# Third norm, loading and edge setup of a graph attention network merged into one stage, its transfers issued together

### Which function is being tuned?

```python
def _layernorm(x, axis=-1, eps=1e-05):
    m = jnp.mean(x, axis=axis, keepdims=True)
    v = jnp.var(x, axis=axis, keepdims=True)
    return (x - m) / jnp.sqrt(v + eps)

def _gat_conv(h_in, src, dst, eattr, W, a_src, a_dst, We, a_e, b, n_nodes):
    h = h_in @ W
    alpha_src = h @ a_src
    alpha_dst = h @ a_dst
    alpha_e = eattr @ We @ a_e                       # eattr: (103125, 16), plus its mean for the loops
    alpha = alpha_src[src] + alpha_dst[dst] + alpha_e
    alpha = jax.nn.leaky_relu(alpha, NEG_SLOPE)
    m = jax.ops.segment_max(alpha, dst, num_segments=n_nodes)
    ea = jnp.exp(alpha - m[dst])
    denom = jax.ops.segment_sum(ea, dst, num_segments=n_nodes)
    return jax.ops.segment_sum(h[src] * (ea / denom[dst])[:, None], dst, num_segments=n_nodes) + b

x = _layernorm(x + sage(x))
x = _layernorm(x + gated(x))
x = _layernorm(x + gcn(x))                           # the third norm
x = _layernorm(x + (gat3(relu(gat2(relu(gat1(x))))) + x))
```

### What was edited?

The third norm, the loading stage and the setup become one stage that begins after the adjacency's memory is given back. SyncE issues the weights first and then the edge lists; ScalarE issues all six attribute transfers, each into a buffer of its own, before the norm's squares. VectorE centres the blocks, then builds the edge weights, then does the reciprocals of the norm, then the edge lists. TensorE's attribute products stand ahead of the products for the scans, and `hi_hot` ahead of the copies of the link rows.

```diff
-    norm("norm2", None)
     early.close()
...
-    attr_landed = [sem(f"attr_landed{k}") for k in range(2)]
+    attr_landed = [sem(f"attr_landed{k}") for k in range(6)]
...
-        attr = stack.enter_context(nc.sbuf_tensor("attr", [P, 2, PART, P], F32))
+        attr = st("attr", [P, 6, PART, P])
+        norm_temp = st("norm_temp", [P, 4, 512])
...
         @block.sync
+            for k, w in weights.items():
+                sp.dma_start(w[:], t[k]).then_inc(weights_landed, 16)
+            for to, of in ((own_sl[:], t["src_sl"]), (src_cl[:], t["src_cl"]), (dst_sl[:], t["dst_sl"]),
+                           (before_sl[:], t["dst_before"]), (after_sl[:], t["dst_after"]), (hi_k[:], d_hi),
+                           (passes_i[:], d_passes)):
+                sp.dma_start(to, of).then_inc(landed, 16)
...
+            sp.wait_ge(normed, NB)
+            sp.dma_start(d_xT, xT[:]).then_inc(x_kept, 16)
...
         @block.vector
+            nc.vector.memset(zeros, 0.0).then_inc(zeroed, 1)
+            for b, (lo, n) in enumerate(BLOCKS):
+                dve.wait_ge(mean_done, b + 1)
+                nc.vector.tensor_tensor(xT[:, lo:lo + n], xT[:, lo:lo + n], psum[:, b, 0:n], ALU.subtract
+                                        ).then_inc(centred, 1)
+            dve.wait_ge(weights_landed, 16 * len(weights))
             for l, (din, dout) in enumerate(LAYERS):
                 last = nc.vector.tensor_copy(
                     we_rep[0:dout, l, :, :], weights[f"w_eT{l}"][:, None, :].to_broadcast([dout, GR, EDIM]))
...
+            for b, (lo, n) in enumerate(BLOCKS):
+                std = norm_temp[:, 2 + b % 2, 0:n]
+                dve.wait_ge(rooted, b + 1)
+                chain.link(nc.vector.reciprocal(std, std))
+                nc.vector.tensor_tensor(xT[:, lo:lo + n], xT[:, lo:lo + n], std, ALU.mult).then_inc(normed, 1)
+            dve.wait_ge(landed, 16 * 7)
...
+            nc.vector.tensor_tensor(hi_hot[:], iota_row[:, None, 0:NT].to_broadcast([P, CH, NT]),
+                                    hi_k[:, :, None].to_broadcast([P, CH, NT]), ALU.is_equal).then_inc(dv, 1)
             for n in range(4):
                 dve.wait_ge(mm, n + 1)
...
-            nc.vector.tensor_tensor(hi_hot[:], iota_row[:, None, 0:NT].to_broadcast([P, CH, NT]),
-                                    hi_k[:, :, None].to_broadcast([P, CH, NT]), ALU.is_equal).then_inc(dv, 1)
             for j in range(6):
                 dve.wait_ge(edge_mm, len(LAYERS) + j + 1)
...
         @block.tensor
+            for b, (lo, n) in enumerate(BLOCKS):
+                nc.tensor.matmul(psum[:, b, 0:n], lhsT=mean_m[:], rhs=xT[:, lo:lo + n],
+                                 start=True, stop=True).then_inc(mean_done, 1)
+            for b, (lo, n) in enumerate(BLOCKS):
+                pe.wait_ge(squared, b + 1)
+                nc.tensor.matmul(psum[:, b, 0:n], lhsT=mean_m[:], rhs=norm_temp[:, b % 2, 0:n],
+                                 start=True, stop=True).then_inc(var_done, 1)
             pe.wait_ge(edge_dv, 1)
...
+            pe.wait_ge(edge_dv, 2)
+            for j in range(6):
+                pe.wait_ge(attr_landed[j], 16)
+                pe.wait_ge(rooted, j + 1)
+                for c in range(PART):
+                    last = nc.tensor.matmul(
+                        psum[:, j, c * len(LAYERS) * GR:(c + 1) * len(LAYERS) * GR], lhsT=attr[:, j, c, :],
+                        rhs=we_ae[:].rearrange("p l g -> p (l g)"), start=True, stop=True)
+                last.then_inc(edge_mm, 1)
             pe.wait_ge(dv, 1)
...
             for s in range(2):
                 prefix_pe(pe, scan_sems, s)
-            pe.wait_ge(edge_dv, 2)
-            for j in range(6):
-                pe.wait_ge(attr_landed[j % 2], 16 * (j // 2 + 1))
...
         @block.scalar
             for j in range(6):
-                if j >= 2:
-                    act.wait_ge(edge_mm, len(LAYERS) + j - 1)
-                act.dma_start(attr[:, j % 2, :, :], t["attr"][:, j * PART:(j + 1) * PART, :]
-                             ).then_inc(attr_landed[j % 2], 16)
+                act.dma_start(attr[:, j, :, :], t["attr"][:, j * PART:(j + 1) * PART, :]).then_inc(attr_landed[j], 16)
+            for b, (lo, n) in enumerate(BLOCKS):
+                act.wait_ge(centred, b + 1)
+                if b >= 2:
+                    act.wait_ge(var_done, b - 1)
+                nc.scalar.activation(norm_temp[:, b % 2, 0:n], xT[:, lo:lo + n], ACT.Square).then_inc(squared, 1)
+            for b, (lo, n) in enumerate(BLOCKS):
+                act.wait_ge(var_done, b + 1)
+                if b >= 2:
+                    act.wait_ge(normed, b - 1)
+                nc.scalar.activation(norm_temp[:, 2 + b % 2, 0:n], psum[:, b, 0:n], ACT.Sqrt,
+                                     bias=eps_col[:]).then_inc(rooted, 1)
```

More of the change, by code:

```diff
@@ L914, in gnn_kernel @@
     iota_row = sb("iota_row", [P, P])
[L915 to L973, removed]
@@ L977, in phase_sems @@
-    def phase_sems(name):
-        return (sem(name + "_mm"), sem(name + "_dv"), sem(name + "_chain"), sem(name + "_stored"),
-                {k: sem(f"{name}_{k}") for k in ("gate", "sq", "std", "nodes")})
     GROUPS = [(g, min(P, CH - g)) for g in range(0, CH, P)]
@@ L1045, in gnn_kernel @@
     end_phase()
-    mm, dv, ch, stored, ac = phase_sems("gat_setup")
+    mm, dv, ch = sem("gat_mm"), sem("gat_dv"), sem("gat_chain")
     edge_mm, edge_dv = sem("edge_mm"), sem("edge_dv")
-    attr_landed = [sem(f"attr_landed{k}") for k in range(2)]
-    masked = sem("attr_masked")
+    attr_landed = [sem(f"attr_landed{k}") for k in range(6)]
+    masked, iota_made = sem("attr_masked"), sem("iota_made")
+    weights_landed, landed, bias_landed = sem("gat_weights"), sem("gat_edges_landed"), sem("bias_landed")
+    wxx_zeroed, zeroed, cleared = sem("wxx_zeroed"), sem("gat_zeroed"), sem("gat_cleared")
+    lo_ready, lo_stored = sem("lo_ready"), sem("lo_stored")
+    mean_done, centred, squared, var_done, rooted, normed = (
+        sem("norm2_" + k) for k in ("mean", "centred", "squared", "var", "rooted", "normed"))
     GR = P // EDIM
@@ L1052, in gnn_kernel @@
     PART = COLS // 6
+    HOPS, ROWS = 7, 6
     with ExitStack() as stack, nc.Block() as block:
-        attr = stack.enter_context(nc.sbuf_tensor("attr", [P, 2, PART, P], F32))
[L1055 to L1065, removed]
@@ L1066, in gnn_kernel, with st @@
-        loops = stack.enter_context(nc.sbuf_tensor("loops", [P, CH], F32))
+        def st(name, shape, dt=F32):
+            return stack.enter_context(nc.sbuf_tensor(name, shape, dt))
+        attr = st("attr", [P, 6, PART, P])
+        we_rep = st("we_rep", [P, len(LAYERS), GR, EDIM])
+        own = st("own", [P, GR])
+        we_ae = st("we_ae", [P, len(LAYERS), GR])
+        sums = st("sums", [P, len(LAYERS)])
+        dst_sl = st("dst_sl", [P, CH], I32)
+        before_sl = st("before_sl", [P, CH], I32)
@@ L1067, in gnn_kernel @@
+        after_sl = st("after_sl", [P, CH], I32)
+        hi_f = st("gat_hi_f", [P, CH])[:]
+        same_next = st("same_next", [P, CH], BF16)
+        last_of = st("last_of", [P, CH], BF16)
+        own_sl = st("own_sl", [P, CH], I32)
+        loops = st("loops", [P, CH])
+        lo_sl = st("lo_sl", [P, CH], I32)
+        lo_bf = st("lo_bf", [P, CH], BF16)
+        src_cl = st("gat_src_cl", [P, CH], I32)
+        norm_temp = st("norm_temp", [P, 4, 512])
         zeros = acc[:, 0, 0:CH + 1]
-        landed = sem("gat_edges_landed")
@@ L1069, in gnn_kernel @@
-        zeroed = sem("gat_zeroed")
-        cleared = sem("gat_cleared")
         @block.sync
         def _(sp):
-            for to, of in ((dst_sl, "dst_sl"), (before_sl, "dst_before"), (after_sl, "dst_after"),
-                           (own_sl, "src_sl")):
-                sp.dma_start(to[:], t[of]).then_inc(landed, 16)
+            for k, w in weights.items():
[4 more added lines that the diff above has]
+                sp.dma_start(to, of).then_inc(landed, 16)
@@ L1077, in _ @@
+            sp.dma_start(w_last[0:WIDE, :], t["w_gat2"]).then_inc(bias_landed, 16)
+            sp.dma_start(w_last[WIDE:WIDE + 1, :], t["b_gat2"].rearrange("c a -> a c")).then_inc(bias_landed, 16)
+            sp.dma_start(b_row[0:1, 0:WIDE], t["b_gat0"].rearrange("c a -> a c")).then_inc(bias_landed, 16)
+            sp.wait_ge(wxx_zeroed, 1)
+            sp.dma_start(wxx[1][WIDE:WIDE + 1, 0:WIDE], t["b_gat1"].rearrange("c a -> a c")
+                         ).then_inc(bias_landed, 16)
             sp.wait_ge(zeroed, 1)
@@ L1078, in _ @@
             sp.dma_start(e_first.rearrange("(p n) one -> p (n one)", p=P), zeros).then_inc(cleared, 16)
+            sp.wait_ge(normed, NB)
+            sp.dma_start(d_xT, xT[:]).then_inc(x_kept, 16)
+            sp.wait_ge(lo_ready, 1)
+            sp.dma_start(e_lo.rearrange("(p n) -> p n", p=P), lo_bf[:]).then_inc(lo_stored, 16)
+            sp.wait_ge(lo_stored, 16)
+            sp.wait_ge(bias_landed, 16 * 4)
```

(57 more changed lines are left out.)

### Where does the old version spend its time?

One profiled execution on the slowest core, in us unless ns is written; L12 is line 12 of the kernel. 1 busy time (PEld: TensorE's weight loads), 2 busy tenths in 40 slices (PEclk: granted clock), 3 DMA queues, 4 the chain that ended last, 5 costly groups with the idle time before them and its releaser, 6 DMA issues. The chain is left out here.

```text
span 2395.7 us, 52225 instructions
## 1 busy us (share of the span) xinstructions
PE 1763.4 (74%) x18592; PEld 1296.1 (54%) x18592; DVE 1620.8 (68%) x5021; ACT 865.5 (36%) x1784; POOL 926.5 (39%) x853
## 2 busy tenths in 40 slices
PE   3777789768857807666599985738999666399996
PEld 1333444333323307555488864627888555288875
DVE  7999711431152258288888865888889488788974
ACT  6444300111121100100577741007787200378761
POOL 2000000000010000277477746746777277177760
PEclk9999999888978955555799995559999755699997
DMA  1323400000000032288244426944444188244430
GB/s 71 115 111 113 143 1 0 1 1 0 0 0 1 1 125 75 65 271 254 82 119 120 123 56 166 301 141 116 120 125 116 56 262 258 92 119 126 120 88 27
DMA packets 130722, 244.36 MB, mean 102 GB/s; under 512 B 35519, under 2 KB 47982, under 8 KB 129390
## 3 DMA queue, kind: packets, MB, share of 16 engines
q1 hardware_dynamic: 86046, 176.81, 23.2%
q0 software_dynamic: 25440, 45.06, 7.6%
q10 hardware_dynamic: 19056, 20.23, 2.9%
HBM read 203.55 MB, written 38.46 MB: 101 GB/s over the span
## 5 line engine op out<-in xcount | busy, mean ns | idle before, releaser
L1348 POOL DMA_INDIRECT sum_ring<-h_tab,gather_row x504 | 563.2, 1118 | 255.9 <-issue 151.7
L1738 PE MATMUL psum<-sum_table,nodes 128*81 128x240 f32 x1800 | 419.8, 367 | 0.0
L1776 PE MATMUL psum<-sum_key_hot,sum_lo_coef 128*128 128x200 bf16 x3456 | 384.5, 260 | 28.5 <-DVE sum_key_hot L1494 14.3
L1776 PEld LDWEIGHTS psum<-sum_key_hot,sum_lo_coef 128*128 128x128 f16 x3456 | 330.5, 114 | 75.5 <-DVE sum_key_hot L1494 21.8
L1694 PE MATMUL psum<-as_parts,sum_table 128*128 128x25 bf16 x7344 | 231.4, 183 | 156.0 <-DVE sum_table L1393 156.0
L1484 DVE TENSOR_TENSOR sum_lo_coef<-sum_lo_hot,coef 128x512 f16<-128x512 f16 x864 | 324.0, 415 | 0.1
L1494 DVE TENSOR_SCALAR sum_key_hot<-iota_key,scan_b 128x200 bf16<-128x200 bf16 x1296 | 303.7, 296 | 18.3 <-PE psum L1776 16.4
L1694 PEld LDWEIGHTS psum<-as_parts,sum_table 128*128 128x128 bf16 x7344 | 211.7, 104 | 176.0 <-issue 176.0
L1668 ACT ACTIVATE sum_table<-psum 128x500 f32<-128x500 f32 x432 | 251.3, 582 | 143.5 <-PE psum L1776 129.9
L1738 PEld LDWEIGHTS psum<-sum_table,nodes 128*81 128x81 f32 x1800 | 251.1, 151 | 59.1
L1348 POOL DMA_INDIRECT xT<-h_tab,gather_row x216 | 242.4, 1122 | 65.9 <-issue 65.6
(11 more groups left out here) (330 smaller groups left out, 2019.1 us busy)
## 6 DMA issues: line engine op xcount, KB each, us to landing
sum_table<-e_lo SPq DMA_DIRECT2D x204, 384.0 KB
sum_lo_hot<-d_lo SPq DMA_DIRECT2D x216, 256.0 KB
d_lo<-adj_lo_hot SPq DMA_DIRECT2D x102, 256.0 KB
sum_ring<-h_tab,gather_row POOLq DMA_INDIRECT x504
attr<-in_attr ACTq DMA_DIRECT2D x6, 1088.0 KB
h_tab<-sum_table ACTq DMA_DIRECT2D x3, 1525.0 KB
xT<-h_tab,gather_row POOLq DMA_INDIRECT x216
d_xT<-xT SPq DMA_DIRECT2D x1, 1600.0 KB, 6.1
```

Source lines behind the costliest of these rows:

```text
L1348: nc.gpsimd.indirect_dma_start(out=ring(p % SLOTS)[:, k, :], out_offset=None, in_=h_tab, in_offset=bass.IndirectOffsetOnAxis(ap=at, axis=0 ...
L1738: last = nc.tensor.matmul(psum[0:WIDE + 1, OUT_BANK + b % 2, 0:BATCH * REG], lhsT=nodes[:, h, 0:WIDE + 1], rhs=table[:, b % 2, h].rearrang ...
L1776: last = nc.tensor.matmul(to[:, :, at:at + WIN], lhsT=lo_coef[:, c % COEF_RING, part, :, k], rhs=key_hot[:, c % SUM_KEY_RING, k].rearrange ...
```

### What were the times without the change?

| what | before |
|---|---|
| median of 3 runs | 2416.57 us (2414.91 to 2420.88) |
| profiled execution | 2397.39 us, span 2395.7 us |
| mean granted TensorE clock | 0.817 |
| busy: PE, DVE, ACT, POOL | 1763.4, 1620.8, 865.5, 926.5 us |
| last operation of the third graph layer ends | 822.0 us |
| last VectorE operation of the setup ends | 964.8 us |

### What happened to the run time?

Run time went down by 0.89%.

The changed kernel takes 2398.07 us in the median of four runs (2392.60 to 2400.62), the kernel before 2418.73 us on the same chip (2414.91 to 2422.75). The ratio is 0.9911, with a 95% interval from 0.9886 to 0.9937: faster by about 21 us, 11 us less than forecast and just above the upper end of the range. The profiled execution took 2392.60 us with a span of 2390.9 us.

What follows compares the result with a forecast made beforehand. VectorE was taken to bound the stretch between graph convolution and first attention layer. Waits removed, 30.5 us, plus 1 us from moved edge work gave about 32 us saved: 2385 us predicted, between 2377 and 2396.

Steps and rivals of the forecast that it cites:

- What bounds the stretch: From the graph convolution's end at 822 us to the first attention layer at 965 us, VectorE's ordered work and waits set the end.
- The waits that go, 30.5 us: VectorE before the first attention layer: waits of 12.2 (loads), 7.4 (edge lists), 2.5 (barrier) and 8.4 us (attribute products) vanish.
- The edge work in the gap of 5.0 us: About 4 us of VectorE's weight work moves into the norm's 5.0 us wait for ScalarE; late weights leave about 1 us gain.
- ScalarE's six issues are hardly felt: ScalarE issues six attribute transfers before the norm's squares, at almost no cost, since TensorE's means hold the squares back anyway.
- The way to the other side: TensorE idles some 45 us before the first attention layer, the clock recovers later, costing 39 us: 2424 us; slower had chance 0.03.

### Why was the prediction right in its direction and wrong in its size?

**What bounds the stretch: right.** VectorE was said to set the end between the third graph layer and the first attention layer. It does so in both kernels. This stretch, from the end of the graph layer's last VectorE operation to the attention layer's first transfer, is "the stage" below. After the change VectorE's waits from 847.7 us to its last operation at 941.0 add up to some 3.5 us.

**The waits that go, 30.5 us: right.** The 12.2 us for the loads, 7.4 for the edge lists, 2.5 at the barrier between loading and setup, and 8.4 for the last attribute products are all absent after the change; 0.8 us of a second barrier goes with them. The attribute products were through at 891.4 us, and VectorE came to the copies at 931.1. This needed the new order of products: with the attribute products put back behind the scans, and the mask of node tiles behind the self loops, the wait of 8.4 us was there again, and the stage was 10.1 us longer.

**The edge work in the gap of 5.0 us, with the weights "a few us late" and a gain of about 1 us: this is the step that failed.** VectorE's edge work on the weights, 4.6 us with its waits and the clearing behind it (876.6 to 881.2 us), did leave its old place. But VectorE waited 15.4 us for the weights ahead of it, with the roots of two blocks ready since 833.2 us, and the norm's reciprocals began 27.1 us after the graph layer's end and not 12.0. The prediction counted the issues of the weights, at 0.43 us each, and had no row for how long they take to land beside the attributes. The term is 4.6 - 15.1, a loss of 10.5 us where 1 us of gain was forecast. Then 31.3 - 10.5 = 20.8 us. The stage became 22.2 us shorter (143.8 to 121.6; 0.9 us of the rest is the wait for the link rows, which is gone too), and the time 20.7 us.

**Main cause.** The gain is the 31 us of VectorE's waits that the early transfers and the new order removed and the 5 us of edge work that left its place, less 15 us by which the norm starts later, because 14 small weight transfers share the transfer engines with the attributes' six transfers of 1088 KB, issued at the same moment. With the attributes issued only once the weights had landed, the last weight took 2.0 us in place of 14.5, and the stage 109.4 us in place of 121.6. With two attribute transfers ahead it took 109.8 us. With the transfers left as they were but VectorE's edge work put behind the third reciprocal, it took 113.1 us. So both halves of the cause are shown: the traffic makes the weights late, and VectorE's fixed order makes the lateness cost.

The Trainium skill, page "DMA: Bandwidth & Descriptors", section "Issuing engines are not separate DMA queues", says that transfers started by different engines run on the same 16 DMA engines and interleave. The trace agrees: the last of SyncE's weights slowed from 2.0 to 14.5 us beside ScalarE's attributes. By its section "Queues, rings and completion order", each DMA engine takes turns between the queues, a packet at a time. The trace agrees: from 824 to 840 us ScalarE's queue moved 793 packets and SyncE's 789, of 6.18 and 0.11 MB. So the weights, though small in bytes, had most of the attributes' stream go ahead of them: its last packets went before 841.5 us, and VectorE had the weights at 843.1. With only two attribute transfers ahead these went by 832 us, and VectorE had the weights at 834.0.

**ScalarE's six issues are hardly felt: right.** They took 4.25 us in all, and the squares still ended when TensorE's products let them: the first root began 11.3 us after the graph layer's end in both kernels. With the edge work put behind the third reciprocal, VectorE waited 4.99 us for it, as in the kernel before.

**The way to the other side: it did not come.** It was that the clock would recover later because TensorE idles ahead of the first layer. TensorE does wait there, but the granted clock is 0.50 over the first 200 us of that layer with the change and without it, and the layer's length only scatters (472.8 and 478.6 us with the change, 470.6 and 477.4 without). The layer's start before, then after (stretch, us, busy of PE, PEld, DVE, ACT, POOL, then clock, share of transfers, GB/s):

```profile
965.80:1165.00 199.20, 117.18 (x2580) 100.78 (x2581) 134.86 (x259) 13.39 (x38) 117.62 (x99) 0.50 0.60 183
...
942.20:1142.00 199.80, 115.99 (x2573) 99.92 (x2573) 132.68 (x251) 10.37 (x31) 112.18 (x99) 0.50 0.62 182
```

**What stays open.** The second attention layer is 5 to 10 us longer in every trace that contains the change (455.2 to 459.5 us, against 449.9 and 450.2 without it). It falls on code that the change does not touch. TensorE's waits of 4.0 to 6.7 us at the gathered products account for part of it, but nothing tried here says why they arise. It explains no more than a part of the miss: the stage alone is 9.8 us short of the forecast of 32. It is open, too, how much of a shorter stage reaches the time. The variants with the attributes held back, with two of them ahead, or with the edge work behind the third reciprocal have a stage 8.5 to 12.3 us shorter than the changed kernel's. Yet they are further ahead of the kernel before by only 2 to 7 us in the medians and 4 to 10 by the ratios, set against the two comparisons of the changed kernel.

### What carries over to other kernels?

Issuing every transfer at the start of a stage makes the whole stage's bytes compete with the few that its first instruction needs: let the small, urgent ones land first, and hold back the bulk until they have, for as long as its own reader can wait. Few bytes are no protection where, as here, the packets of two queues take turns one for one. An engine that works in order should meet the operand that comes last as late as its other work allows; here three reciprocals were enough to hide it. A larger buffer is worth something only where a wait for the buffer is on the path; with the products reordered, two served better than six issued at once (a stage of 109.8 us against 121.6).

### What was unexpected of the hardware?

A transfer of 0.5 KB took 2.0 us with nothing large beside it and 14.5 us beside 1088 KB transfers from another engine's queue. SyncE's own issues stretched as well: from 0.43 us each in quiet to 1.54, 2.37 and 2.8 us for the edge lists in the crowd.

TensorE ran the 204 attribute products back to back for 43.7 us, and the granted clock stayed at 0.50 of full speed, the lower of its two levels (1.2 GHz), throughout; it had fallen there from 1.00 while TensorE stood idle for the weights. The stretch from 836 to 880 us in the changed kernel's windows (busy us of each engine, then clock, share of transfers, GB/s):

```profile
836.00:843.00 7.00, 0.00 (x0) 0.00 (x0) 0.00 (x0) 0.00 (x0) 0.00 (x0) 0.54 1.01 380
...
860.00:880.00 20.00, 20.00 (x96) 20.00 (x95) 19.59 (x23) 1.61 (x3) 0.00 (x0) 0.50 0.23 93
```
